# One gather in 64 replaced by single-row transfers issued on SyncE and ScalarE

### What does this kernel compute?

```python
e = item_emb[uv_adjacency]          # 4096 x 64 rows out of a table of 100000 x 128
r = rating_emb[ratings]             # 5 rows
p = user_emb[nodes]
x = jax.nn.relu(jnp.concatenate([e, r], axis=-1) @ w1 + b1)
x = jax.nn.relu(x @ w2 + b2)
pb = jnp.broadcast_to(p[:, None, :], x.shape)
a = jax.nn.relu(jnp.concatenate([x, pb], axis=-1) @ wa1 + ba1)
a = jax.nn.relu(a @ wa2 + ba2)
logits = (a @ wa3 + ba3)[..., 0]
attn = jax.nn.softmax(logits, axis=-1)
return jnp.einsum('nk,nkd->nd', attn, x)
```

### Which lines change?

In groups 1 to 31 the last chunk of the last tile (128 item rows) is no longer gathered by GpSimd. SyncE fetches 32 of its rows, eight per quarter of the group, and ScalarE 96, eight in each of 12 rounds, two behind each of its four activations; each row is one transfer into a buffer of its own, `gathered_x`. At the head of such a round ScalarE reads eight offsets from SBUF into registers. The offsets are byte offsets, made by VectorE (row number times 512) once per group, and the user rows are now addressed in the same way. The first group's user rows get a buffer of their own, and some stages around the user rows and the one-hot move by one round.

```diff
-R_PT, R_PCOPY, R_PW, R_PX = 11, 11, 12, 13
-R_USER0, R_USER1 = 14, 4
-R_ONEHOT = 1
+R_PT, R_PCOPY, R_PW, R_PX = 12, 12, 13, 14
+R_USER0, R_USER1 = 15, 4
+R_ONEHOT = 2
...
+ROW_BYTES = 4 * D
+R_HALF0, R_HALF1, R_XOFF = 8, 13, 15
+
+X_TILE, X_CHUNK = GT - 1, CPT - 1
+X_PHASE = 8
+X_SP = GQ * X_PHASE
+X_AFTER = (2, 2, 2, 2)
+X_ROUND = sum(X_AFTER)
+X_ACT = P - X_SP
+X_ROUNDS_PER_LOAD = 1
+X_FIRST = 1
...
+        user_bytes = user_emb.bitcast(U8).rearrange("n d -> (n d)")
+        item_bytes = item_emb.bitcast(U8).rearrange("n d -> (n d)")
...
+        def has_x(g):
+
+            return not isinstance(g, int) or 0 < g < GROUPS
...
+        def load_offsets(engine, offsets, table_rows):
+            return nc.values_load_multi_w_load_instructions(
+                offsets, [engine], min_val=0, max_val=ROW_BYTES * (table_rows - 1),
+                skip_runtime_bounds_check_because="row numbers of the table, times a row's bytes")[1]
+
+        def row_at(table_bytes, offset):
+            return table_bytes[bass.ds(offset, ROW_BYTES)].rearrange("(a d) -> a d", a=1)
...
+            def load_xidx(g):
+                col = X_TILE % QT * CPT + X_CHUNK
+                with nc.allow_non_contiguous_dma(reason="row numbers of one chunk"):
+                    sp.dma_start(xidx_row[:], edge_idx[g, X_TILE // QT, :, col:col + 1]
+                                 .rearrange("p a -> a p")).then_inc(s_xidx_row, 16)
+
             def load_users(part):
                 at = USER_ROWS * part
-                picked = nc.values_load_multi_w_load_instructions(
-                    nidx_row[0:1, at:at + USER_ROWS], [mybir.EngineType.SP], min_val=0,
-                    max_val=USERS - 1,
-                    skip_runtime_bounds_check_because="node indices name rows of the table")[1]
-                for k, user in enumerate(picked):
-                    sp.dma_start(user_rows[at + k:at + k + 1, :], user_emb[bass.ds(user, 1), :]
-                                 ).then_inc(s_user[part], 16)
+                offsets = load_offsets(mybir.EngineType.SP, user_off[0:1, at:at + USER_ROWS], USERS)
+                for k, offset in enumerate(offsets):
+                    sp.dma_start(user_rows[at + k:at + k + 1, :].bitcast(U8),
+                                 row_at(user_bytes, offset)).then_inc(s_user[part], 16)
+
+            def load_items(part):
+                at = X_PHASE * part
+                offsets = load_offsets(mybir.EngineType.SP, x_off[0:1, at:at + X_PHASE], ITEMS)
+                for k, offset in enumerate(offsets):
+                    sp.dma_start(gathered_x[at + k:at + k + 1, :].bitcast(U8),
+                                 row_at(item_bytes, offset)).then_inc(s_x_sp, 16)
...
             def group(g, _):
                 more = group_live(g, 0) and group_live(g, -1)
                 users_more = group_live(g, 0) and group_live(g, -2)
-                for q in range(GQ):
-                    if more:
-                        sp.wait_ge(s_t, done(g, QT * q + QT - 1, 0))
-                        load_idx(g + 1, q)
-                    if q == 0 and group_live(g, 2):
-                        sp.wait_ge(s_out_c, g - 1)
-                        sp.dma_start(out[g - 2], out_rows[:]).then_inc(s_out, 16)
-                    if q == 2 and more:
-                        wait_counted(s_ut, staged, g, isinstance(g, int) and g + 2)
-                        if users_more:
-                            wait_counted(s_nidx_row, listed, g, isinstance(g, int) and (g + 2) * 16)
-                        wait_counted(s_onehot, encoded, g, isinstance(g, int) and g * GQ + GQ)
-                        load_ratings(g + 1)
-                    if q >= 2 and users_more:
-                        load_users(q - 2)
-                    if q < 2 and more:
-                        load_users(q + 2)
-                    if q == 1 and users_more:
-                        load_nidx(g + 2)
-                if not isinstance(g, int):
-                    sp.reg_add(staged, staged, 1)
-                    sp.reg_add(listed, listed, 16)
-                    sp.reg_add(encoded, encoded, GQ)
+                if more:
+                    sp.wait_ge(s_t, done(g, QT - 1, 0))
+                    wait_counted(s_user_off, halves, g, lambda g: 2 * (g + 1))
+                    load_idx(g + 1, 0)
+                if group_live(g, 2):
+                    sp.wait_ge(s_out_c, g - 1)
+                    sp.dma_start(out[g - 2], out_rows[:]).then_inc(s_out, 16)
+                if users_more:
+                    load_nidx(g + 2)
+                    count(halves, 1, g)
+                if more:
+                    if not (isinstance(g, int) and g == 0):
+                        wait_counted(s_x_off, listed, g, lambda g: g)
+                    load_xidx(g + 1)
+                    count(listed, 1, g)
+                    load_users(2)
+                if has_x(g):
+                    load_items(1)
+
+                if more:
+                    sp.wait_ge(s_t, done(g, 2 * QT - 1, 0))
+                    load_idx(g + 1, 1)
+                    load_users(3)
+                if has_x(g):
+                    load_items(2)
+
+                if more:
+                    sp.wait_ge(s_t, done(g, 3 * QT - 1, 0))
+                    wait_counted(s_onehot, encoded, g, lambda g: g * GQ + GQ)
+                    load_idx(g + 1, 2)
+                    load_ratings(g + 1)
+                    count(encoded, GQ, g)
+                if has_x(g):
+                    load_items(3)
+
+                if users_more:
+                    sp.wait_ge(s_nidx, 16)
+                    wait_counted(s_ut, staged, g, lambda g: g + 2)
+                    wait_counted(s_user_off, halves, g, lambda g: 2 * (g + 2) - 1)
+                    load_users(0)
+                    count(staged, 1, g)
+                    count(halves, 1, g)
+
+                if more:
+                    sp.wait_ge(s_t, done(g, 4 * QT - 1, 0))
+                    load_idx(g + 1, 3)
+                if users_more:
+                    load_users(1)
+                if more:
+                    sp.wait_ge(s_nidx, 16)
+                    wait_counted(s_x_off, listed, g, lambda g: g + 1)
+                    load_items(0)
...
                     for c in range(CPT):
+                        if has_x(g) and (r, c) == (X_TILE, X_CHUNK):
+                            continue
...
+            def load_item_offsets(r):
+                at = X_SP + X_ROUND * (r - X_FIRST)
+                size = min(X_ROUND * X_ROUNDS_PER_LOAD, P - at)
+                return at, load_offsets(mybir.EngineType.Activation, x_off[0:1, at:at + size], ITEMS)
+
+            def load_items(part, r, stage):
+                at, offsets = part
+                first = X_SP + X_ROUND * (r - X_FIRST) + sum(X_AFTER[:stage])
+                for row in range(first, min(first + X_AFTER[stage], P)):
+                    act.dma_start(gathered_x[row:row + 1, :].bitcast(U8),
+                                  row_at(item_bytes, offsets[row - at])).then_inc(s_x_act, 16)
+
             def group(g, rounds):
+                part = None
                 for r in range(rounds):
+                    items = has_x(g) and X_FIRST <= r and X_SP + X_ROUND * (r - X_FIRST) < P
+                    if items and (r - X_FIRST) % X_ROUNDS_PER_LOAD == 0:
+                        part = load_item_offsets(r)
                     if r % HT == H_EXPSUM and softmax_live(g, r):
                         act.wait_ge(s_sub, softmaxes(g, r))
                         nc.scalar.activation(expo[:], shifted[:], ACT.Exp).then_inc(s_exp, 1)
@@ -380,18 +471,28 @@
                         act.wait_ge(s_l1, done(g, r, LAG_L1))
                         nc.scalar.activation(x1_hi[:, (r - LAG_L1) % 2, :], ps_l1[:], ACT.Relu
                                              ).then_inc(s_x1_hi, 1)
+                    if items:
+                        load_items(part, r, 0)
                     if live(g, r, LAG_L2):
                         act.wait_ge(s_l2, done(g, r, LAG_L2))
                         nc.scalar.activation(x2[:, (r - LAG_L2) % X2_SLOTS, :], ps_l2[:],
                                              ACT.Relu, bias=b2_col[:, 0:1]).then_inc(s_x2, 1)
+                    if items:
+                        load_items(part, r, 1)
                     if live(g, r, LAG_A1):
                         act.wait_ge(s_a1, done(g, r, LAG_A1))
                         nc.scalar.activation(a1_hi[:, (r - LAG_A1) % 2, :], ps_a1[:], ACT.Relu
                                              ).then_inc(s_a1_hi, 1)
+                    if items:
+                        load_items(part, r, 2)
+                    if r == X_FIRST - 1 and has_x(g):
+                        act.wait_ge(s_x_off, g)
                     if live(g, r, LAG_A2):
                         act.wait_ge(s_a2, done(g, r, LAG_A2))
                         nc.scalar.activation(a2[:, (r - LAG_A2) % A2_SLOTS, :], ps_a2[:], ACT.Relu,
```

(93 more changed lines are left out.)

### What does the profiler show before the change?

The page is one execution under the profiler, slowest core; times in us unless marked ns, Lnnn a source line. Parts: engine busy times, 40 slices in busy tenths (PEclk is TensorE's granted clock), DMA queues, the critical chain, the costliest instruction groups (busy, mean ns, idle before and its releaser), DMA issues.

```text
span 2621.1 us, 45265 instructions
## 1 busy us (share of the span) xinstructions
PE 2432.6 (93%) x9923; PEld 1472.0 (56%) x9923; DVE 1997.7 (76%) x3355; ACT 1353.2 (52%) x2210; POOL 1948.9 (74%) x2053
## 2 busy tenths in 40 slices
PE   5799999999999999999999999999999999999997
PEld 3466655555555555555555555555555555555553
DVE  4488777777777777877877777778778777777787
ACT  2455555555555555555555555555555555555553
POOL 7777777777777777777777777777777777777772
PEclk9899999999999999999999999999999999999998
DMA  3222212222222222122222222222222222222210
GB/s 96 59 59 62 60 55 60 60 59 59 58 56 61 60 59 61 55 60 61 59 60 59 57 60 61 59 60 56 60 60 59 60 57 58 60 59 60 60 53 20
DMA packets 105388, 154.39 MB, mean 59 GB/s; under 512 B 57895, under 2 KB 67182, under 8 KB 105086
## 3 DMA queue, kind: packets, MB, share of 16 engines
q0 software_dynamic: 65568, 134.41, 18.7%
q1 hardware_dynamic: 39646, 18.43, 3.8%
HBM read 150.58 MB, written 2.10 MB: 58 GB/s over the span
## 4 chain that ended last, share of the span: by engine, by line
POOL 66%; issue 22%; PE 8%; SPq 2%; POOLq 1%; DVE 1%; DMA 1%; ACT 0%; DVEq 0%
POOL gathered L327 66%; SPq L254 1%; PE ps_a L673 1%; PE ps_l L640 1%; PE ps_l L579 1%; PE ps_a L579 1%; PE ps_t L622 1%; PE ps_bc L691 1%; POOLq L341 1%; PE ps_lg L655 0%; DMA rating_rows<-in_rating_emb 0%; PE ps_a L675 0%; PE ps_l L642 0%; DVE weighted L489 0%; SPq L249 0%
## 5 line engine op out<-in xcount | busy, mean ns | idle before, releaser
L327 POOL DMA_INDIRECT gathered<-in_item_emb,idx x2048 | 1947.6, 951 | 624.3 <-issue 623.4
L381 ACT ACTIVATE x_hi<-ps_l 128x512 fp32r<-128x512 f32 x512 | 305.3, 596 | 662.5 <-PE ps_l L642 662.5
L515 DVE SCALAR_TENSOR_TENSOR a_lo<-ps_a,a_hi 128x512 fp32r<-128x512 f32 x512 | 353.3, 690 | 308.0 <-ACT a_hi L389 306.3
L640 PE MATMUL ps_l<-e,w_f 128*128 128x512 f32 x1024 | 527.1, 597 | 0.8 <-DVE x_lo L500 0.8
L673 PE MATMUL ps_a<-x,wa_f 128*128 128x512 f32 x1024 | 522.2, 591 | 0.6 <-DVE a_lo L515 0.6
L500 DVE SCALAR_TENSOR_TENSOR x_lo<-ps_l,x_hi 128x512 fp32r<-128x512 f32 x512 | 352.6, 689 | 147.8 <-ACT x_hi L381 142.5
L484 DVE COPY e<-ps_t 128x512 f32<-128x512 f32 x512 | 351.9, 687 | 136.0 <-PE ps_t L622 129.9
L385 ACT ACTIVATE x<-ps_l,b_col 128x512 f32<-128x512 f32 x512 | 351.6, 687 | 196.8 <-PE ps_l L579 165.1
L622 PE MATMUL ps_t<-cst,gathered 128*128 128x128 f32 x2048 | 325.8, 282 | 129.5 <-DMA gathered<-in_item_emb,idx 123.4
L642 PE MATMUL ps_l<-onehot,rating_st 128*128 128x512 f32 x512 | 408.9, 799 | 0.0
L675 PE MATMUL ps_a<-ind,user_st 128*128 128x512 f32 x512 | 407.9, 797 | 0.0
(11 more groups left out here) (60 smaller groups left out, 2233.4 us busy)
## 6 DMA issues: line engine op xcount, KB each, us to landing
user_rows<-in_user_emb SPq DMA_DIRECT2D x3968, 0.5 KB
gathered<-in_item_emb,idx POOLq DMA_INDIRECT x2048, 2.5
rate_raw<-in_ratings SPq DMA_DIRECT2D x128, 80.0 KB
idx<-in_edge_idx SPq DMA_DIRECT2D x128, 8.0 KB
x<-in_node_of_edge SPq DMA_DIRECT2D x1, 2048.0 KB, 13.9
out_rows_dram<-out_rows SPq DMA_DIRECT2D x32, 64.0 KB
nidx_row<-in_node_idx SPq DMA_DIRECT2D x31, 0.5 KB
w_f<-in_w SPq DMA_DIRECT2D x1, 128.0 KB, 2.2
```

Source lines behind the costliest of these rows:

```text
L327: return nc.gpsimd.indirect_dma_start(out=dst, out_offset=None, in_=table, in_offset=bass.IndirectOffsetOnAxis(ap=index, axis=0))
L515: nc.vector.scalar_tensor_tensor(a1_lo[:, k, :], ps_a1[:], 0.0, a1_hi[:, k, :], ALU.max, ALU.subtract).then_inc(s_a1_lo, 1)
L640: nc.tensor.matmul(ps_l1[:], w1_f[:, 0, :], e[:, t % 2, :], start=True, stop=False)
```

### What were the times without the change?

| | kernel before |
|---|---|
| time, median of 3 (lowest to highest) | 2622.31 us (2620.97 to 2622.91) |
| time of the profiled execution, and its span | 2622.91 us, 2621.1 us |
| granted TensorE clock, mean | 0.993 |
| TensorE busy | 2432.6 us (93%) |
| VectorE busy | 1997.7 us (76%) |
| GpSimd busy | 1948.9 us (74%) |
| ScalarE busy | 1353.2 us (52%) |
| chain that ended last, by engine | POOL 66%; issue 22%; PE 8%; the rest 5% |
| transfers of single user rows, issued by SyncE | 3968 of 0.5 KB |

### Did it help?

Faster: a run takes 1.1% less time than it did.

| | kernel before | changed kernel |
|---|---|---|
| time, median (lowest to highest) | 2622.61 us (2620.97 to 2623.12), 4 runs | 2593.16 us (2592.99 to 2594.71), 4 runs |
| ratio to the kernel before | | 0.9891, 95% interval 0.9879 to 0.9904 |
| profiled execution, its span | 2622.91 us, 2621.1 us | 2592.99 us, 2591.2 us |
| granted TensorE clock, mean | 0.993 | 0.98 |

The account below looks back on a forecast made before the run. GpSimd's gathers were taken as the bound: 2,622 us less 31 x 1.256 = 38.9 us gives 2,583 us; with about 2 us for longer ScalarE rounds, 2,585 us, 8 times in 10 between 2,578 and 2,625 us.

Parts of the forecast that it names:

- GpSimd as the bound: GpSimd's gathers set the kernel's pace: 2,048 gathers, 1.256 us each with issue gap; GpSimd stays last after the change.
- The price of 38.9 us: On GpSimd, one gather fewer in each of 31 groups saves 31 x 1.256 = 38.9 us, 2,622 to 2,583 us.
- Row transfers hidden: On ScalarE, two issues (0.8 us) run during each activation, offset load fills idle time; hardly 0.1 or 0.2 us per round shows.
- SyncE in time: On SyncE, 32 more row transfers per group at 0.41 us add 13 to 15 us, just about what is free.
- ScalarE as the place where the gain could leak: ScalarE is the tight place: 3.3 us of issues plus 0.6 us load in each of 12 rounds per group.
- its rival: ScalarE issues do not overlap activations; 372 rounds grow 0.5 us, 186 us, 84.5 absorbed: about 2,685 us; slower overall 0.18.
- TensorE's waits for gathers: TensorE's idle time ending with a gather's landing falls from 123.4 by 38.9 to 84.5 us, 0.23 us per round.

### Why was the prediction right, and where it was 8 us off?

**GpSimd as the bound: right.** The prediction said that the kernel runs at the pace of GpSimd's gathers and that 31 fewer of them would shorten it. GpSimd issues without a stop from 4.4 us to the last gather in both kernels, its gaps stay at 305 ns, and its stream became 30.9 us shorter; with 1.0 us more behind the last gather this is the whole change in span, 29.9 us. This is the main cause of the measured gain: 2,017 gathers instead of 2,048.

**The price of 38.9 us: too high by 8 us.** The step that failed is "with GpSimd still last, 2,622 falls to 2,583 us". It multiplied 31 by the mean pitch of 1.256 us and took the other 2,017 gathers to stay as they were. They did not: their mean went from 951 to 955 ns. That is about 7.4 us (busy time fell by 1947.6 - 1925.5 = 22.1 us where 31 x 951 ns is 29.5 us). All of the growth is in gathers that overlap one of seven VectorE operations with only SBUF operands (the one-hot, the normalising of the attention, its sign copy and its join, two steps of the user rows, the item offsets): these gathers average 975 ns before and 996 ns after, and all others 945 ns in both. With the first four of these operations cut from 512 columns to one the changed kernel took 2573.76 us and the kernel before 2611.64 us, 37.9 us apart, and the gathers took 946 ns in both. So 31 undisturbed gathers are worth nearly the predicted sum, and the overlap with VectorE took 8 us back. The mean of 951 ns beside a median of 944 ns was a sign of this in the profile before: the 7 ns are 14.3 us over 2,048 gathers (16.0 us if only the time above 944 ns is counted, 12.9 us of it beside these operations), which a change in timing could make larger or smaller.

**Row transfers hidden: right.** The prediction expected two issues behind each activation to run while it executes, and the reading of offsets to fall into the wait before `x_hi`. ScalarE's timeline in the changed kernel, one round (start, duration in us; ACTq is its instruction stream):

```profile
1253.16 0.60 ACT L472 ACTIVATE x_hi<-ps_l 128x512 fp32r<-128x512 f32 x1 [1.07 <-PE ps_l L780]
1253.23 0.79 ACTq L458 DMA_DIRECT2D gathered_x<-in_item_emb  x2
1254.07 0.69 ACT L478 ACTIVATE x<-ps_l,b_col 128x512 f32<-128x512 f32 x1 [0.31 <-PE ps_l L704]
1254.14 0.52 ACTq L458 DMA_DIRECT2D gathered_x<-in_item_emb  x2
```

Two issues take 0.52 to 0.79 us and begin 0.07 us after the activation does. Without any of the transfers, and with the gathers still removed, the kernel took 2592.97 us, against 2593.16 us with them. They cost nothing that can be seen here. The reading of the offsets stayed in that run; what bears on it is that ScalarE still waited 634.9 us for TensorE before `x_hi`, 662.5 us before the change.

**SyncE in time: right, with a term sized too high.** The prediction took 0.41 us per row. With a ready-made byte offset 32 rows took 10.2 to 10.8 us in the changed kernel's timeline, 0.33 us each, against 13.0 us; a register operation of 37 ns per row, 3,968 in the trace before, is gone, and gaps with it. The trace has no wait of TensorE for the rows in `gathered_x`.

**ScalarE as the place where the gain could leak: wrong place.** The prediction kept about 2 us for longer rounds on ScalarE, and its rival priced rounds that grow by 0.5 us at 2,685 us. It also let TensorE's waits for gathers fall by the whole 38.9 us to 84.5 us; 110.6 us are left of 123.4 us. GpSimd never waited longer than its ordinary gap of 0.3 us, so nothing of that kind reached it. The leak was between VectorE and GpSimd, which the prediction did not name.

What is not settled: why VectorE's operations meet the gathers at worse moments after the change. The row transfers are not needed for it (2592.97 us without them), nor is the missing gather (with all 2,048 gathers and the rest of the change, row transfers included, the kernel took 2631.64 us, gathers of 954 ns); no run has the rest of the change without both. Moving the load of the ratings early in the kernel before made TensorE lag, so that its last transposes of a group's tile 14 started 6.7 us behind the end of the tile's last gather (2.8 us without the move), and left the gathers at 951 ns. Putting it back late in the changed kernel, together with the stages of the user rows, gave 2587.88 us with a spread of 7 us; in the one execution traced the excess of gathers beside the seven operations fell from 19.7 to 13.3 us (12.2 us in the kernel before). That points to the stages of the user rows, alone or with the load, but no run moved them by themselves.

### What carries over to other kernels?

Where an engine runs without a pause, compare the mean of its instruction with the median: the difference can be waiting inside the instruction. Look for what overlaps the long ones; here it was another engine's operations, and a change in timing made it larger. Price a removed instruction at its undisturbed pitch, and keep a separate term for the disturbance of those that remain. And ask of a chain that passes through another engine whether that engine still waits for the first one: TensorE held 36% of the chain here while it waited 110.6 us for GpSimd.

### What did the runs show of the hardware?

- A gather by GpSimd (128 rows of 512 B) takes 944 ns of its 1.249 us pitch, and up to 1.49 us beside VectorE operations with only SBUF operands. Not every such operation does it: beside the sum `out_T` gathers stayed at 944 ns. And it depends on the moment: in the changed kernel a one-hot of 0.48 us that started 1.0 to 1.2 us after a gather's start made the next gather 1,108 ns long on average, and the normalising of the attention together with the copy behind it 1,327 ns.
- The Trainium skill, "SBUF — State Buffer", section "Who interferes with whom", says that VectorE operations with two SBUF inputs disturb only GpSimd instructions that read SBUF. In the kernel before, eight of the 76 gathers that ran beside the attention's join `attn_w` (two SBUF inputs of full width) and no other of the seven operations took 4.0 us more in all than 944 ns each, half a microsecond apiece. So the trace puts gathers, which take their row numbers from `idx` in SBUF, among the disturbed. It is a matter of the moment here too: in the changed kernel none of 83 such gathers was over 970 ns. No run took `attn_w` away alone.
- A single-row transfer takes ScalarE's instruction stream 0.26 us and runs beside an activation that it issued just before.
- 320 KB of ratings moved while gathers were in flight held gathered rows up. With the load alone started 3.3 us earlier in the kernel before, the last transposes of a group's tile 13 started 7.4 us behind the end of the tile's last gather instead of 3.5 us, and TensorE's mean granted clock fell from 0.993 to 0.974. In the changed kernel the same lag is 6.2 us and the mean clock 0.98; there the clock stood at 0.50, the lower of its two levels (1.2 GHz), from 1346.8 to 1350.0 us, behind a pause of TensorE of 3.15 us that ended at 1345.84 us.
